# Layer norms of an attention layer: the inverse deviation by logarithm, exponential and a Newton step

**Trace summary.** One profiled execution on the slowest core, in us unless ns is written; L12 is line 12 of the kernel. 1 busy time (PEld: TensorE's weight loads), 2 busy tenths in 40 slices (PEclk: granted clock), 3 DMA queues, 4 the chain that ended last, 5 costly groups with the idle time before them and its releaser, 6 DMA issues. The chain is left out here.

```text
span 2482.8 us, 41923 instructions
## 1 busy us (share of the span) xinstructions
PE 2360.6 (95%) x15776; PEld 1448.1 (58%) x15776; DVE 1938.1 (78%) x3175; ACT 1756.4 (71%) x2680; POOL 1221.1 (49%) x602
## 2 busy tenths in 40 slices
PE   5999999999999999999999967899999999999997
PEld 4666766766666666767667633555444444444444
DVE  4888888888888889888888864566778778877862
ACT  3777777777777777777777734655777777777775
POOL 0568678688587686696696783521210211112000
PEclk9999999999999999999999986999999999999999
DMA  3000000000000000000000001000100000000001
GB/s 88 14 1 29 14 1 29 15 1 28 14 1 29 14 29 1 14 29 1 1 29 1 1 28 49 1 1 1 56 29 1 29 29 25 6 29 1 1 1 27
DMA packets 25366, 43.24 MB, mean 17 GB/s; under 512 B 3016, under 2 KB 21968, under 8 KB 23120
## 3 DMA queue, kind: packets, MB, share of 16 engines
q1 hardware_dynamic: 25168, 40.56, 4.8%
HBM read 25.87 MB, written 14.68 MB: 16 GB/s over the span
## 5 line engine op out<-in xcount | busy, mean ns | idle before, releaser
L1557 DVE TENSOR_REDUCE la_mxc<-la_ring 128x1 f32<-128x402 f32 x1024 | 536.4, 570 | 145.8 <-PE la_ring L1209 133.5
L577 ACT ACTIVATE SP<-SP 128x1024 f32<-128x1024 f32 (+1 forms) x448 | 440.5, 1004 | 231.3 <-DVE SP L688 230.6
L1398 ACT ACTIVATE la_pT<-la_st 128x1024 f32<-128x1024 f32 (+1 forms) x448 | 453.8, 1025 | 147.6 <-PE la_st L1239 111.9
L570 ACT COPY SP<-S 128x512 f32<-128x512 f32 (+1 forms) x832 | 467.0, 592 | 97.9 <-PE S L378 59.4
L676 DVE TENSOR_TENSOR mxk<-S,mxk 128x512 f32<-128x512 f32 (+1 forms) x704 | 484.9, 689 | 59.7 <-ACT SP L570 13.2
L688 DVE TENSOR_TENSOR SP<-SP,pM 128x1024 f32<-128x1024 f32 (+1 forms) x448 | 499.9, 1135 | 0.7 <-PE pM L440 0.7
L314 POOL TENSOR_TENSOR acc<-SP 128x2048 f32<-128x2048 f32 x64 | 294.4, 4599 | 335.0 <-ACT SP L577 334.3
L423 PE MATMUL pO<-SP,V 128*64 128x256 f32 (+1 forms) x3328 | 417.2, 388 | 8.3 <-DVE OA L696 8.3
L376 PE MATMUL S<-qh,cTh 128*128 128x512 f32 (+1 forms) x832 | 346.1, 416 | 2.3 <-DVE ql L662 1.4
L318 POOL TENSOR_TENSOR acc<-SP,acc 128x2048 f32<-128x2048 f32 x64 | 292.9, 4576 | 83.0 <-ACT SP L577 81.7
L378 PE MATMUL S<-qh,cTl 128*128 128x512 f32 (+1 forms) x832 | 327.7, 394 | 0.0
(11 more groups left out here) (207 smaller groups left out, 3191.1 us busy)
## 6 DMA issues: line engine op xcount, KB each, us to landing
kv_scratch<-kv SPq DMA_DIRECT2D x8, 1664.0 KB, 5.4
la_kvb<-kv_scratch SPq DMA_DIRECT2D x8, 1664.0 KB, 7.0
ctx_tok<-in_ctx SPq DMA_DIRECT2D x8, 768.0 KB
out<-xs SPq DMA_DIRECT2D x4, 256.0 KB, 2.3
SP<-in_L_xattn_wq SPq DMA_DIRECT2D x1, 512.0 KB, 3.7
SP<-in_L_xattn_wk SPq DMA_DIRECT2D x1, 512.0 KB, 4.6
V<-in_L_xattn_wv SPq DMA_DIRECT2D x1, 512.0 KB, 5.2
wo_sb<-in_L_xattn_wo SPq DMA_DIRECT2D x1, 512.0 KB, 5.4
```

Source lines behind the costliest of these rows:

```text
L570: nc.scalar.copy(SP[0:w, n % NB, tile_slot(t), :], ring[(KT * n + t) % RING][0:w, :]).then_inc(s_ev, 1)
L577: nc.scalar.activation(tiles, tiles, ACT.Exp).then_inc(ex, 1)
L1398: nc.scalar.activation(pT[0:w, i % 3, :], st[i % 2][0:w, :], ACT.Exp).then_inc(ex, 1)
L1557: nc.vector.reduce_max(mxc[:, c % 2, qt, j, k:k + 1], bank(("M", c, m))[:, 0:CH], AX.X).then_inc(r_dve, 1)
```

**Timings so far.**

| what | value |
|---|---|
| time, median of 3 | 2483.93 us (2483.47 to 2484.12) |
| time of the profiled execution | 2484.68 us, its span 2482.8 us |
| busy share PE, DVE, ACT, POOL | 95%, 78%, 71%, 49% |
| L1383 table loads (square root) | 4 of 1283 ns |
| L1436, L1467, L1489, L1492 table loads (exponential) | 1 of 1283 ns each |
| L1383 square roots | 5, mean 300 ns |
| L1513 reciprocals | 5, median 166 ns |

**Computes.**

```python
def _ln(x, g, b):
    m = jnp.mean(x, axis=-1, keepdims=True)
    v = jnp.var(x, axis=-1, keepdims=True)
    return (x - m) / jnp.sqrt(v + EPS) * g + b
...
h = _ln(x, ln1_g, ln1_b)            # x: 8 x 256 x 128, EPS = 1e-5
q, k, v = ...                       # 16 heads of 8, rotary embedding
x = x + (_attn(q, k, v, causal=True) @ sa_wo + sa_bo)
h = _ln(x, ln2_g, ln2_b)
q = ...                             # k, v from y: 8 x 1601 x 128
x = x + (_attn(q, k, v, causal=False) @ ca_wo + ca_bo)
h = _ln(x, ln3_g, ln3_b)
return x + (gelu(h @ fc1_w + fc1_b) @ fc2_w + fc2_b)
```

**Change tried.** ScalarE loads one table set with logarithm and exponential at the start of the layer and none after it. It computes y = exp(-0.5 ln(v + eps)), in two operations with a semaphore between them. VectorE then makes one Newton step, y (1.5 - 0.5 (v + eps) y y), in five operations, three of which wait for the one before, in place of the reciprocal.

```diff
             def deviation(layer, lo, hi, ag, count, sd):
                 act.wait_ge(ag, count)
-                nc.scalar.activation(std[:, layer, QT * lo:QT * hi], mv[:, layer, QT * lo:QT * hi, 1], ACT.Sqrt, bias=eps_c[:]).then_inc(sd, 1)
+                i = logs[0] = logs[0] + 1
+                to = std[:, layer, QT * lo:QT * hi]
+                nc.scalar.activation(to, mv[:, layer, QT * lo:QT * hi, 1], ACT.Ln, bias=eps_c[:]).then_inc(log, 1)
+                act.wait_ge(log, i)
+                nc.scalar.activation(to, to, ACT.Exp, scale=-0.5).then_inc(sd, 1)
...
+            act.preload_act_table_set("natural_log_exp_and_others")
             deviation(0, 0, 1, ag1, 1, sd1)
             deviation(0, 1, B, ag1, 2, sd1)
-            act.preload_act_table(ACT.Exp)
...
                 if s == 6:
                     deviation(1, 0, 1, ag2, 1, sd2)
-                    act.preload_act_table(ACT.Exp)
...
                     if c == 0 and kt == 3:
                         deviation(1, 1, B - 1, ag2, B - 1, sd2)
-                        act.preload_act_table(ACT.Exp)
                     if c == 2 and kt == 1:
                         deviation(1, B - 1, B, ag2, B, sd2)
-                        act.preload_act_table(ACT.Exp)
...
             def inverse(layer, lo, hi, sd, count, rs):
                 dve.wait_ge(sd, count)
-                nc.vector.reciprocal(rstd[:, layer, QT * lo:QT * hi], std[:, layer, QT * lo:QT * hi]).then_inc(rs, 1)
+                k, cols = newton[0], slice(QT * lo, QT * hi)
+                newton[0] += 4
+                y, r, v = std[:, layer, cols], rstd[:, layer, cols], mv[:, layer, cols, 1]
+                nc.vector.tensor_tensor(r, y, y, ALU.mult).then_inc(root, 1)
+                nc.vector.tensor_scalar(v, v, eps, 1.0, ALU.add, ALU.mult).then_inc(root, 1)
+                dve.wait_ge(root, k + 2)
+                nc.vector.tensor_tensor(r, r, v, ALU.mult).then_inc(root, 1)
+                dve.wait_ge(root, k + 3)
+                nc.vector.tensor_scalar(r, r, -0.5, 1.5, ALU.mult, ALU.add).then_inc(root, 1)
+                dve.wait_ge(root, k + 4)
+                nc.vector.tensor_tensor(r, r, y, ALU.mult).then_inc(rs, 1)
```

More of the change, by code:

```diff
@@ L926, in layer1_attentions @@
         st_mm, ex, pv, o_ev, rd = sem("st_mm"), sem("ex"), sem("pv"), sem("o_ev"), sem("rd")
+        log, root = sem("log"), sem("root")
         W_LOADS, S_LOADS, C_LOADS = 16 * 5, 16 * 6, 16 * 7
@@ L1380, in _ @@
         def _(act):
+            logs = [0]
             def deviation(layer, lo, hi, ag, count, sd):
                 act.wait_ge(ag, count)
-                nc.scalar.activation(std[:, layer, QT * lo:QT * hi], mv[:, layer, QT * lo:QT * hi, 1], ACT.Sqrt, bias=eps_c[:]).then_inc(sd, 1)
+                i = logs[0] = logs[0] + 1
[3 more added lines that the diff above has]
+                nc.scalar.activation(to, to, ACT.Exp, scale=-0.5).then_inc(sd, 1)
             def normed_copy(use, to, layer, b):
@@ L1509, in statistics @@
                 last.then_inc(ag_done, 1)
+            newton = [0]
             def inverse(layer, lo, hi, sd, count, rs):
                 dve.wait_ge(sd, count)
-                nc.vector.reciprocal(rstd[:, layer, QT * lo:QT * hi], std[:, layer, QT * lo:QT * hi]).then_inc(rs, 1)
+                k, cols = newton[0], slice(QT * lo, QT * hi)
[9 more added lines that the diff above has]
+                nc.vector.tensor_tensor(r, r, y, ALU.mult).then_inc(rs, 1)
             def normed(layer, b, to, use, rs, count, xn):
```

**Effect.** About level: a run takes 0.35% less time than it did.

The kernel with the change took 2472.75 us (median of 7 executions, 2471.52 to 2481.82), the kernel before in the same comparison 2483.71 us (median of 7, 2478.34 to 2484.12). The ratio is 0.9965, 95% interval 0.9952 to 0.9979: 8.7 us less, between 5.2 and 11.9 us (the medians alone differ by 11.0 us). The forecast was 2480.4 us with a range of 2478.0 to 2482.4 us, within 0.2%. One thing must be known to read single times here: executions of one and the same kernel differ by several us, in the traces by how long TensorE's clock stays low at the layer's start, behind the self-stage deviation and near the kernel's end, and those of the kernel before lie in two groups about 5 us apart: of 21 later ones 9 took 2478.7 to 2481.9 us and 12 took 2483.8 to 2489.2 us.

A forecast was written before the change was run, and what follows sets the result against it. The prediction took TensorE, busy 95% of the span, to bound the second layer. Its terms, -5.4 + 1.7 + 0.2 = -3.5 us, gave 2480.4 us, 0.14% less, with a range of 2478.0 to 2482.4 us.

The forecast's parts named there:

- three waits of TensorE for ScalarE: Behind the three deviations inside the loops: TensorE's idle waits of 1.96, 2.50 and 1.34 us shrink, 5.4 us gained.
- VectorE's Newton steps in the loops: Five dependent operations replace one reciprocal: 0.7 us more at the first and second loop deviations, 0.3 us at the third.
- The waits: Cross stage: TensorE's 2.50 and 1.34 us waits for ScalarE lose 2.1 and 1.34 us, as ScalarE comes free 2.2 us earlier.
- the price of a wait: In the loops: each TensorE wait was counted at its own length, 1.96 + 2.1 + 1.34 us, with no clock term.
- The forecast's own way past its bound: In the loops: VectorE's extra work hides and three TensorE waits vanish in full, -5.8 us, 2478.1 us; over 0.2% faster: chance 0.20.
- The self stage: At the first deviation in the loops: 1.96 us of TensorE's wait gained, 0.7 us paid for VectorE's added operations.
- the second term that was mis-sized: VectorE's five operations at the self-stage deviation, at 0.15 to 0.2 us each, were to cost 0.7 us more.
- The start: Start of the layer: the chain grows about 2 us, but a load falls away and VectorE has 2.90 us of waiting; 0.2 us cost.

**Why the prediction was wrong.**

**The main cause.** The forecast was 3.5 us less: 5.4 us won from three waits of TensorE for ScalarE, 1.7 us paid to VectorE's Newton steps in the loops and 0.2 us to the layer's start. The kernel came out 8.7 us quicker in one comparison and 6.7 us in another. The gain comes from two places in the cross stage, where ScalarE no longer holds TensorE up with two table loads around a square root; they were forecast at 2.4 us after the Newton steps' cost (2.1 + 1.34 - 0.7 - 0.3) and brought 6.05 us. With only these two deviations changed the kernel took 0.9974 of the time of before (6.5 us less), the whole change in the same rounds 0.9973 (6.7 us less); with the loads put back behind these two and all else as in the change it took 1.0012. TensorE's lead over the kernel before grows by 6.0 to 6.1 us there in four traces with the change in these places; in a trace with the old deviations there it does not grow (-0.5 us).

**The waits: right.** The forecast took TensorE's waits of 2.50 and 1.34 us for ScalarE from the trace and expected 2.1 and 1.34 us of them to go. Both went in full, 3.84 us; the deviation holds ScalarE for 0.5 us in place of 2.87 us.

**The step that failed: the price of a wait, with the clock left out.** The forecast let a wait of TensorE cost its own length. In the kernel before the granted clock was 0.57 on average over 4 us behind each of these two waits, part of it at 1.2 GHz, with TensorE busy for 4.00 and 3.63 us of them. In the kernel after it is 1.00 at the same places. The lead won there is 6.05 us, VectorE's longer chain takes about 1.0 us back, as much as was forecast (without the Newton steps in the loops the lead is 7.1 us), so about 3.3 us of the gain are by estimate the clock (7.1 - 3.84). This is the term that was missing from the sum. Two figures bear it out: 4 us at 0.57 in place of 1.00 can cost 1.7 us, 3.4 us for both places; and behind the first place alone, up to 1760 us of the kernel before, the lead grows by 4.1 us in all five traces with the change there, with or without the Newton steps, 1.6 us more than the wait of 2.50 us. In the three traces with the loads in the cross stage the clock fell behind five of six waits; with the change in these places it fell behind none of ten. The page "TensorE: Matmul & The Clock Gate" of the Trainium skill, section "What's actually happening", says that the clock gate follows how busy TensorE has been recently; the trace agrees as to the falls behind these waits. That a busy TensorE gets its clock back at once is not so: with the loads put back it was busy for 13.78 of 14 us at a clock of 0.51. The forecast's own way past its bound, that VectorE's extra work hides and all three waits vanish for 5.8 us, is not what happened: the Newton steps cost 1.81 us in the self stage and about 1.0 us in the cross stage.

**The self stage: over-rated.** The forecast counted 1.96 us gained and 0.7 us paid to the Newton step. Of the wait 1.69 us went (it is now 0.27 us), but the step, the second term that was mis-sized, costs 1.81 us there: the wait for VectorE rises from 0.45 to 2.56 us, and with a plain copy in its place it is 0.76 us. The five operations were priced at 0.15 to 0.2 us each; two of them took 0.65 and 0.66 us, held up beside GpSimd's multiplications of the rotary embedding and done within 0.05 us of them, and the two scalings after them took 2.53 us in place of 1.47 us, as they now ran beside GpSimd's longer operations (1.29 and 1.26 us in place of 1.42 us for two). The clock falls behind this wait, as it fell behind the old one in the kernel before (0.57 over the 4 us from 1573 us), so nothing of the clock is won here. The lead within this part stood at 3.0 us behind the place of the old wait and at 0.3 us or less behind the new one. At its end it was 0.1, -1.1, -2.0 and -3.3 us in four traces, in which the low clock behind the new wait lasted 3, 7, 10 and 14 us; without the step the clock stayed up and the lead was 2.8 us. So the self-stage deviation gained nothing. The page "SBUF — State Buffer" of the Trainium skill, section "SBUF: two separate sides", says that VectorE and GpSimd share a pair of ports which one of them holds for a whole instruction; the trace agrees, as the same small operations took 0.17 us in the cross stage with GpSimd at rest, and the last of the five, begun 0.01 us ahead of GpSimd's next operation, took 0.16 us.

**The start: right, or nearly.** A cost of 0.2 us was forecast, and none shows. The lead at the layer's first projection was 1.43 us, and 1.36 us before the layer began. With the new start alone the kernel's ratio to before was 1.0008 (0.9997 to 1.0019).

**The spread: not seen.** The three times of before, within 0.7 us of each other, hid that executions of this kernel fall into two groups about 5 us apart. In the first comparison six of seven executions of before lay in the slower group and six of seven of the change below 2475 us, which makes its medians differ by 11.0 us; in a second comparison they differ by 7.15 us. In the profiles 5.3 us of the lead arise at the layer's start, where the clock rose near 1539 us before and near 1523 us after. An early rise does not need the change: of the kernel before and two others with its start one rose near 1524 us and two near 1539 us, and a second trace of the change rose near 1531 us. The section of the Trainium skill's page named above for the clock, "What's actually happening" in "TensorE: Matmul & The Clock Gate", says that the point of the rise differs between runs of one kernel, and these traces agree; it puts the difference at half a microsecond, where the two traces of the change lie about 8 us apart, and the measurement decides. How often either occurs was not settled, nor whether the change makes an early rise likelier; what the two comparisons show beyond the 6.05 us of the cross stage, 2.7 and 0.7 us, is therefore left open.

**What to carry to other kernels.**

Where TensorE is the bound, price a wait of it by its own length and then look at the granted clock in the microseconds behind it: here the clock was worth almost as much as the waits (an estimated 3.3 against 3.84 us). When work is moved from ScalarE to VectorE, look at what GpSimd does at that very place before small operations are priced by their rows elsewhere. And before a difference of 5 us is explained, see how far single executions of the same kernel lie apart.

**What was not expected of the hardware.**

- Pauses of TensorE of 2.5 and 1.3 us, after long work at full clock, were followed by stretches at half clock (0.57 over 4 us behind each in the kernel before), the longest in the run with the loads put back: 0.51 over the 14 us from 1749 us on, with TensorE busy for 13.78 us of them.
- Of the same start of the layer one execution held the low clock to 1539 us and another only to about 1524 us, although TensorE was busy without a gap from 1523 to 1529 us in the kernel before (6.00 of 6.00 us at 0.50).
- Two VectorE operations on 128x2 values took 0.65 and 0.66 us beside GpSimd's 128x256 operations, ending within 0.05 us of them, and 0.17 us each without them.
- The exponential over 128x2 values took 0.20 us, the logarithm 0.30 us. One table load follows another or an operation with no more than 0.03 us between, so a pair costs 2.57 us.
